# Token routing one loop step sooner, the split of the down weights later, and two slices of the shared layer moved behind the experts

## What was changed

`RANKS_AT` goes from step 14 to step 13, so that every part of the first routing moves one loop step ahead (`best(0)` is done at the end of step 11, since it needs a copy made there). POOL issues one scatter in step 14, two in step 15 and three in step 16, with the small `rstd` operations of the second norm between them; before it was one in step 15 and three in step 16. The four `wd_rest` leave the shared layer's fifth group and are done around and behind the wait for the scatters. Only one slice of the sixth group is done ahead of the experts instead of three, and `shared_out` of the fifth group comes behind the first expert's up product. The first six expert tiles are loaded into a part of the buffer that the raw down weights don't use, so their loads no longer wait for `wd_rest`.

```diff
-    SLICES_AHEAD = 3
+    SLICES_AHEAD = 1
-    RANKS_AT = T - 2
+    RANKS_AT = T - 3
...
-        xs, ys = part(XS_RING, XW), part(YS_RING, D)
+        at[0] = E * D - (XS_RING - XS_BESIDE) * XW - YS_RING * D
+        ys, xs_ring = part(YS_RING, D), part(XS_RING, XW)
...
+        def xs(t):
+
+            return xs_ring[:, (t + XS_RING - XS_BESIDE) % XS_RING, :]
... (SyncE: the loads of the expert tiles)
             sp.wait_ge(S["padded"], 16 * E)
-            sp.wait_ge(S["wd_split"], WD_PARTS)
             for t in range(ET):
+                if t == XS_BESIDE:
+                    sp.wait_ge(S["wd_split"], WD_PARTS)
... (POOL)
-                if t == T - 1:
+                if t == T - 2:
                     pool.wait_ge(S["rows_filled"], 32)
                     stamp_first(0)
                     scatter(0, 0, range(0, 1))
+                if t == T - 1:
+                    scatter(0, 0, range(1, 3))
                 if t == T:
-                    scatter(0, 0, range(1, G4))
+                    scatter(0, 0, range(3, G4))
+                    scatter(1, 0, range(0, 2))
                 if 1 <= t:
                     rstd(t - 1)
...
-            scatter(1, 0)
+            scatter(1, 0, range(2, G4))
... (PE)
-            shared_in(NG_FIRST, range(SLICES_AHEAD - 1))
-            shared_out(NG_FIRST - 1)
-            shared_in(NG_FIRST, (SLICES_AHEAD - 1,))
+            shared_in(NG_FIRST, range(SLICES_AHEAD))
...
             turn_xs(0)
             turn_xs(1)
             expert_in(0)
+            shared_out(NG_FIRST - 1)
             turn_xs(2)
             expert_in(1)
... (DVE, in step(t))
-                if t == RANKS_AT - 2:
-                    best(0)
                 if t == RANKS_AT - 1:
                     choose_first(0)
                     second_best(0)
...
                     logits_read(TURNED_AT.index(t), result_1)
+                if t == RANKS_AT - 2:
+                    best(0)
... (DVE, the fifth group of the shared layer and what follows)
                     shared_h(n)
-                    wd_rest(n - 4 * SJ)
                     offs.append(weights_at(n - 4 * SJ))
...
+            wd_rest(0)
             hs_product(n_ahead)
-            for n in range(n_ahead + 1, n_ahead + SLICES_AHEAD - 1):
+            wd_rest(1)
+            for n in range(n_ahead + 1, n_ahead + SLICES_AHEAD):
                 shared_h(n)
-            hs_rest(n_ahead + SLICES_AHEAD - 2)
+            hs_rest(n_ahead + SLICES_AHEAD - 1)
             dve.wait_ge(S["we_in"], 16 * WE_PARTS)
             for g in range(TG):
                 for c in range(2):
                     dve.wait_ge(scattered[g][c], 16 * G4)
             copy_w_in(0, offs.pop(0))
             copy_w_in(1, offs.pop(0))
-            add_shared((NG_FIRST - 1) * SG)
+            wd_rest(2)
             copy_w_in(2, offs.pop(0))
-            add_shared((NG_FIRST - 1) * SG + 1)
+            wd_rest(3)
             copy_w_in(3, offs.pop(0))
-            hs_product(n_ahead + SLICES_AHEAD - 1)
...
-            hs_rest(n_ahead + SLICES_AHEAD - 1)
+            add_shared((NG_FIRST - 1) * SG)
             expert_h(0)
+            add_shared((NG_FIRST - 1) * SG + 1)
             eh_rest(0)
```

More of the change, by code:

```diff
@@ L18 @@
 XS_RING = 10
+XS_BESIDE = 6
 YS_RING = 4
@@ L76, in build @@
     XW = D + 4
+    BUFS = E * D + XS_BESIDE * XW + 2 * KD * P + 4 * P
     REGION = T * P + P
@@ L116, in build @@
             vo_sb = early_sb("vo_sb", [P, B, KC, D])
+            early_sb("unused_between", [P, BUFS - B * KD * HM - B * KC * D])
             ws_raw = early_sb("ws_raw", [P, KD * 2 * SHID + SJ * D])
@@ L126, in build @@
         wsi_low = sb("wsi_low", [P, KD, 2 * SHID], F32R)
-        expert_bufs = sb("expert_bufs", [P, B * KD * HM + B * KC * D])
+        expert_bufs = sb("expert_bufs", [P, BUFS])
         we_sb = sb("we_sb", [P, E, GU])
@@ L256, in build @@
         wso_raw = probs[:, :, :].rearrange("p a m -> p (a m)")[:, 0:SJ * D].rearrange("p (j d) -> p j d", j=SJ)
-        hp_last = xs[:, 0:SJ, 0:ST]
+        hp_last = xs_ring[:, 0:SJ, 0:ST]
         spare = sg[:, 0, 0:CONST_BLOCKS * (XW - D)].rearrange("p (n c) -> p n c", n=CONST_BLOCKS)
@@ L300, in shared_bank @@
             if m < SLICES_AHEAD:
-                return (quad[:, 1, 0, :], quad[:, 1, 1, :], quad[:, 0, 1, :])[m]
+                return quad[:, 1, m, :]
             return (turned[:, 1 - last, :], turned[:, last, :], quad[:, 0, 0, :], quad[:, 0, 1, :],
                     quad[:, 1, 0, :], quad[:, 1, 1, :])[(m - SLICES_AHEAD) % 6]
+        def xs(t):
+            return xs_ring[:, (t + XS_RING - XS_BESIDE) % XS_RING, :]
         def gu_bank(t):
@@ L359, in load @@
             def load(t, row):
-                sp.dma_start(xs[:, t % XS_RING, :], xs_dram[bass.ds(row, P), :]).then_inc(xs_in[t % XS_RING], 16)
+                sp.dma_start(xs(t), xs_dram[bass.ds(row, P), :]).then_inc(xs_in[t % XS_RING], 16)
             sp.wait_ge(S["experts_set"], 3)
@@ L744, in shared_in @@
                         pe.wait_ge(S["hp_set"], n - 3)
-                    if 0 <= m < 2:
+                    if 0 <= m < SLICES_AHEAD:
                         pe.wait_ge(S["hp_set"], n - 1)
[L747 to L751, removed]
+                    if SLICES_AHEAD <= m < SLICES_AHEAD + 2:
+                        pe.wait_ge(S["xst_set"], last_tile + m - SLICES_AHEAD)
+                    if SLICES_AHEAD + 2 <= m < SLICES_AHEAD + 6:
                         pe.wait_ge(S["eh_set"], ET)
-                    if 9 <= m:
+                    if SLICES_AHEAD + 6 <= m:
                         pe.wait_ge(S["hp_set"], n - 5)
@@ L824, in turn_xs @@
                 for k in range(KD):
-                    last = transpose(turned[:, t % 2, k * P:(k + 1) * P], xs[:, t % XS_RING, k * P:(k + 1) * P], ident[:, :])
+                    last = transpose(turned[:, t % 2, k * P:(k + 1) * P], xs(t)[:, k * P:(k + 1) * P], ident[:, :])
                 last.then_inc(S["xst_in_ps"], 1)
@@ L830, in expert_in @@
                 pe.wait_ge(S["w_in_set"], t + 1)
-                if t == 1:
-                    pe.wait_ge(S["hp_set"], NG_FIRST * SJ + SLICES_AHEAD)
-                if t >= 3:
+                if t < 3:
+                    pe.wait_ge(S["hp_set"], (NG_FIRST - 1) * SJ + t + 1 if t < 2 else NG_FIRST * SJ + SLICES_AHEAD)
+                else:
                     pe.wait_ge(S["eh_set"], t - 2)
@@ L1061, in _ @@
                 shared_silu(n)
+            hs_high(NG_FIRST * SJ + SLICES_AHEAD - 1)
             def xst_out(t):
@@ L1090, in _ @@
             xst_out(1)
-            hs_high(NG_FIRST * SJ + SLICES_AHEAD - 1)
             xst_out(2)
@@ L1484, in _ @@
             copy_w_in(1, offs.pop(0))
-            add_shared((NG_FIRST - 1) * SG)
+            wd_rest(2)
             copy_w_in(2, offs.pop(0))
-            add_shared((NG_FIRST - 1) * SG + 1)
+            wd_rest(3)
             copy_w_in(3, offs.pop(0))
-            hs_product(n_ahead + SLICES_AHEAD - 1)
             def keep_fields(t):
                 dve.wait_ge(xs_in[t % XS_RING], (t // XS_RING + 1) * 16)
-                v.tensor_copy(keep[:, t, :].bitcast(I32), xs[:, t % XS_RING, D:D + 2].bitcast(I32)).then_inc(S["kept"], 1)
+                v.tensor_copy(keep[:, t, :].bitcast(I32), xs(t)[:, D:D + 2].bitcast(I32)).then_inc(S["kept"], 1)
             def expert_h(t):
```

## The program it belongs to

```python
x = x + xattn(layernorm(x), ctx)              # 8 heads, 77 keys
xt = layernorm(x).reshape(-1, 256)
gates = softmax(xt @ Wg.T)                    # 16 experts
scores, inds = top_k(gates, 2); scores = scores / sum(scores)
h = silu(xt @ We_gate[e]) * (xt @ We_up[e])   # 128 wide, only the two chosen experts are needed
y = sum over the two choices of scores * (h @ We_down[e])
shared = silu(xt @ Ws_gate.T) * (xt @ Ws_up.T) @ Ws_down.T   # 512 wide
x = x + y + sigmoid(xt @ Wsg.T) * shared
```

## The kernel as it stood

| | |
|---|---|
| time, median of 3 runs | 254.55 us (254.37 to 254.66) |
| the profiled execution's own time | 255.92 us |
| its span in the profile | 254.4 us |
| PE busy | 243.6 us (96%) |
| DVE busy | 190.0 us (75%) |
| POOL busy | 149.8 us (59%) |
| ACT busy | 143.0 us (56%) |
| chain that ended last, by engine | PE 53%, POOL 16%, DVE 12%, DMA 7%, issue 7% |
| POOL scatters of tokens (L510) | 32, together 33.9 us, mean 1060 ns |

### One profiled run, no edit

The page is one execution under the profiler, slowest core; times in us unless marked ns, Lnnn a source line. Parts: engine busy times, 40 slices in busy tenths (PEclk is TensorE's granted clock), DMA queues, the critical chain, the costliest instruction groups (busy, mean ns, idle before and its releaser), DMA issues.

```text
span 254.4 us, 6301 instructions
## 1 busy us (share of the span) xinstructions
PE 243.6 (96%) x1843; PEld 229.5 (90%) x1843; DVE 190.0 (75%) x551; ACT 143.0 (56%) x390; POOL 149.8 (59%) x190
## 2 busy tenths in 40 slices
PE   7999999999999999999999999799999999999974
PEld 7898998997998998879999998799999999989963
DVE  0798788895775699558978885688888888842994
ACT  2745447575645553853464434688888888853200
POOL 8813779886465434787778850376776776770000
PEclk9999999999999999999999999999999999999999
DMA  6999991000000006999366624687776653325993
GB/s 218 376 379 384 338 236 4 0 3 0 0 3 0 1 2 181 317 377 366 105 190 198 189 84 114 144 268 211 199 214 182 198 179 124 107 91 162 388 350 128
DMA packets 31898, 44.57 MB, mean 175 GB/s; under 512 B 7116, under 2 KB 24729, under 8 KB 31609
## 3 DMA queue, kind: packets, MB, share of 16 engines
q1 hardware_dynamic: 23608, 26.77, 35.6%
q0 software_dynamic: 3792, 10.43, 11.0%
q10 hardware_dynamic: 4464, 6.97, 8.4%
HBM read 27.51 MB, written 18.77 MB: 182 GB/s over the span
## 4 chain that ended last, share of the span: by engine, by line
PE 53%; POOL 16%; DVE 12%; DMA 7%; issue 7%; ACT 2%; SPq 2%; ACTq 0%; POOLq 0%; DVEq 0%
PE quad L838 15%; POOL tokens_by_expert L510 13%; PE result L627 10%; PE quad L602 8%; PE result L847 6%; PE turned L825 4%; PE turned L614 3%; DMA attn_w<-in_wq_t 2%; PE turned L590 2%; DMA rows<-results 2%; DVE probs L1190 2%; POOL results L551 2%; PE turned L783 1%; DMA expert_bufs<-tokens_by_expert 1%; DVE x_all L1532 1%
## 5 line engine op out<-in xcount | busy, mean ns | idle before, releaser
L551 POOL DMA_INDIRECT results<-expert_bufs,keep x47 | 49.7, 1057 | 29.6 <-ACT expert_bufs L1086 28.4
L838 PE MATMUL quad<-expert_bufs,rows 128*128 128x128 f32 x376 | 49.5, 275 | 0.0
L838 PEld LDWEIGHTS quad<-expert_bufs,rows 128*128 128x128 f32 x376 | 45.9, 191 | 0.0
L759 PE MATMUL quad<-x,wsi_high 128*128 128x256 f32 x224 | 40.9, 283 | 0.0
L510 POOL DMA_INDIRECT tokens_by_expert<-rows,pos x32 | 33.9, 1060 | 10.5 <-issue 7.6
L627 PE MATMUL result<-vo_sb,pt_sb 128*128 128x256 f32 (+1 forms) x160 | 37.8, 382 | 0.3 <-DVE x_all L1225 0.2
L759 PEld LDWEIGHTS quad<-x,wsi_high 128*128 128x128 f32 x224 | 34.3, 189 | 0.2
L627 PEld LDWEIGHTS result<-vo_sb,pt_sb 128*128 128x128 f32 (+1 forms) x160 | 29.5, 190 | 4.7 <-issue 0.7
L759 PE MATMUL quad<-x,wsi_low 128*128 128x256 f32 x112 | 31.4, 280 | 0.0
L1454 DVE COPY rows<-we_sb 128x512 f32 x47 | 28.5, 609 | 0.1
L847 PE MATMUL result<-wd_high,x 128*128 x94 | 28.0, 322 | 0.0
(11 more groups left out here) (199 smaller groups left out, 590.1 us busy)
## 6 DMA issues: line engine op xcount, KB each, us to landing
expert_bufs<-tokens_by_expert SPq DMA_DIRECT2D x47, 130.0 KB
we_sb<-in_w_expert ACTq DMA_DIRECT2D x4, 1024.0 KB
tokens_by_expert<-filler SPq DMA_DIRECT2D x1, 3968.0 KB, 23.1
tokens_by_expert<-tokens_by_expert SPq DMA_DIRECT2D x16, 130.0 KB
rows<-in_x_t SPq DMA_DIRECT2D x4, 512.0 KB, 10.8
expert_bufs<-in_w_expert ACTq DMA_DIRECT2D x1, 2048.0 KB, 14.8
rows<-results SPq DMA_DIRECT2D x4, 512.0 KB, 6.9
we_sb<-results SPq DMA_DIRECT2D x4, 512.0 KB, 7.4
```

The source lines that it names most:

```text
L551: pool.indirect_dma_start(results_dram, bass.IndirectOffsetOnAxis(keep[:, t, 0:1].bitcast(U32), 0), ys[:, t % YS_RING, :], None).then_inc( ...
L759: last = mm(shared_bank(n)[:, half * ST:(half + 1) * ST], wsi[a][:, k, c:c + P], x2t_cols(b, k, g * ST, ST), start=(k == 0 and (a, b) == P ...
L838: last = mm(gu_bank(t)[:, part * P:(part + 1) * P], w_in[:, t % W_RING, c:c + P], xst[:, t % 2, k, :], start=(k == 0), stop=(k == KD - 1))
```

## Timing with the edit

Slower: a run takes 1.1% more time than it did.

The change made the kernel slower: 257.79 us (256.55 to 258.35, six runs) against 254.46 us (254.01 to 254.66, six runs) for the kernel before: 3.3 us by the medians, and by the ratio, 1.0107 with a 95% interval of 1.0078 to 1.0135, some 2.7 us.

The account below looks back on a forecast made before the run. PE was taken to bound the kernel almost everywhere. The fifth turn 1.45 us sooner, 2.85 us more work behind the experts and waits of 0.56 and 1.76 us there gave 0.9 us sooner: 253.6 us, range 251.8 to 255.2.

Parts of the forecast that it names:

- the first weight copy: Where the experts begin: `wd_rest(1)` was to hold the first copy of the expert weights until about 152.7 us.
- The sum for PE's arrival: Ahead of the experts: PE reaches the rows sooner by two slices, 2 x 1.4 us, less 1.15 us.
- PE's idle time is all there is to win: Whole kernel: PE bounds almost everywhere; its idle time was about 2.2 us around the first experts, 0.56 and 1.76 behind.
- The residual that comes 0.9 us late in the loop: Loop step 12: `choose_first` and `second_best` replace `best(0)` on DVE, delaying the residual about 0.9 us; PE loses that.
- The whole delay at the end of the loop: End of the loop: the late residual and the last two `rstd`, 1.1 us later, delay PE by 1.15 us together.
- The scatters end 1.5 us sooner through the early routing: Scatters: the first starts about 2.4 us sooner, but `rstd` of tile 13 between them leaves 1.5 us at their end.
- The scatters without the weight split beside them win 2.4 us: Scatters on POOL: those beside `wd_rest` are stretched, one to 1.86 us from 0.97; without it POOL wins about 2.4 us.
- So the rows come 3.9 us sooner: Ahead of the experts: early routing and scatters without `wd_rest` beside them bring the expert rows some 3.9 us sooner.
- The fifth tile turned at 158.9 us: First experts: PE turns the fifth expert tile at 158.9 us instead of 160.38, 1.45 us sooner.
- Two slices more behind the experts fill the waits there: Behind the experts: PE has 2.85 us more work, fills the 0.56 us wait and comes 0.85 us later to the 1.76.
- The step to the end: Behind the experts: DVE's earlier results release PE sooner from the 1.76 us wait, so the end comes 0.9 us sooner.
- The strongest way to slower: Loop step 13: DVE's routing and delayed `rstd` cost PE 2.5 us, experts start no sooner, 255.3 us; chance of slower 0.24.

## Looking back

### Why the prediction was wrong

**The main cause.** The prediction gave 253.6 us, a gain of 0.9 us; measured were 257.79 us, a loss of about 3. The change brings PE to the experts 3.9 us sooner (150.5 us instead of 154.4) but the expert rows only 1.7 us sooner, and it puts PE's 2.9 us of ready work, the down product of the fifth shared group, behind the wait. PE idles 1.84 us for the rows of the first tile and 0.81 us for those of the second, and then runs at half its clock, 1.2 GHz, for over 3 us. With that down product alone put back ahead of the experts the kernel took 254.14 us, 3.65 us less, and was 0.4% faster than the kernel before.

**The step that failed.** The prediction had the rows come 3.9 us sooner and PE only 1.65 us sooner (two slices of 1.4 us less 1.15 us of delay in the loop), so that PE would wait for no row, and only for the first weight copy. It is the other way round: the rows came 1.7 us sooner and PE 3.9. The sum for PE's arrival leaves out the down product, 2.87 us, which the change moves behind the first expert's product as well (2.8 and 2.87 us less the 1.55 measured in the loop, and less 0.3 us by which the two executions differed before, are 3.8); the sum for the rows counts a gain from the early routing that did not come. And what PE does behind a pause was taken at full clock, a term of 1.5 us put at nothing.

**What bounds the kernel.** The prediction said that PE's idle time is all there is to win, and named the places. That held for the idle time (though around the first experts it was 0.51 and 1.42 us before, 1.9 in all and not 2.2): the best variant, with the down product ahead of the experts and the routing at its old step, took 253.45 us and has the least of it, 8.4 us of its span against 10.8 before and 11.3 in the change. But PE's busy time is not fixed either: at half clock it grew by 1.7 us.

**The residual that comes 0.9 us late in the loop.** Right: PE's wait for it is 0.87 us. The whole delay at the end of the loop was put at 1.15 us and is about 1.55 us (112.00 less 110.13, less 0.3 us that the two executions already differed by): a second wait of 0.27 us came in the next step, and the last norm is waited for 0.70 us instead of 0.61.

**The scatters end 1.5 us sooner through the early routing.** This failed. The first scatter came 1.45 us sooner, not 2.4. It was not the positions that it waited for: they were ready at 100.31 us, 0.97 us ahead of it, and in the kernel before 0.67 us ahead. In both kernels it starts 0.94 us after the end of POOL's own small copy into `rows`, and this copy stands in POOL's queue behind the product of the softmax and `rstd`, and ended at 100.34 us. Then a third block of small norm operations between the scatters (0.78 us), a wait of 0.47 us for scatters to land, and a last scatter of the batch stretched to 1.27 us took up the rest: the second batch begins at 126.51 us, before at 126.46. With the routing put back alone the scatters run at nearly the same times (126.50 us, last one at 147.16), and the first load is issued at 149.88 us, 0.56 us sooner than in the change, of which 0.3 us is the earlier difference between the executions. The early routing costs PE about 1.5 us in the loop and buys nothing.

**The scatters without the weight split beside them win 2.4 us.** The mechanism held, and the size nearly: with the routing put back alone, where only the split is gone from beside the scatters, the first scatter of the second batch to the end of the last takes 21.62 us instead of 23.79, 2.2 us less, and the first load is issued 2.3 us sooner than before (149.88 instead of 152.16 us). In the change itself it is 1.9 us (21.93 us): the scatter of 1.86 us is gone, but those of the last group still take 1.02 to 1.11 us. The Trainium skill, "GPSIMD Engine Reference", section "Specifications", says that GpSimd's SBUF interfaces are shared with VectorE and that an instruction of VectorE with two SBUF inputs contends for them; the split is such an instruction, and the trace agrees: 1.86 us for the scatter that started 0.2 us after a split did, 0.97 us for the one before it.

**So the rows come 3.9 us sooner.** They came 1.7 us sooner (150.44 instead of 152.16 us for the first load's issue), all of it from the weight split. How much of the loss this error alone explains is not shown by any run. By an estimate it is small: the first weight copy, which the forecast rightly saw held by the split until 152.7 us, came at 152.95 and ended near 153.4, so with the rows in time the first expert product could have started some 0.6 us before its 154.03.

**The fifth tile turned at 158.9 us.** It was turned at 161.54, 2.6 us later. From the first expert product to the fifth turned tile the changed kernel needs 7.51 us, and 5.98 us (154.39 to 160.37) in the kernel whose idle time is filled with 20 unused matmuls and whose clock stays at 1.00. So 1.5 us of the 2.6 are the half clock, and 1.1 that the first product began later, 154.03 us against the 152.9 that the forecast then implies. At the granted clock of 0.50 the first expert product took 1.29 us instead of 0.89 and the down product 3.99 instead of 2.87. Of these 1.5 us about 1 us shows in the time: with the idle time filled the kernel took 256.84 us. The Trainium skill, "TensorE: Matmul & The Clock Gate", Part 1, says that the throttled state is the default and that activity releases it. The rows agree in that the clock fell behind idle time, rose again while PE was busy, and did not fall where the idle time was filled; which state is the default no run here shows.

**Two slices more behind the experts fill the waits there.** Right in the main: the wait of 0.56 us is gone and that of 1.76 us fell to 0.62. By the forecast's sum nothing was to be left of it, so 0.6 us of its miss lie here. With three slices and the down product put back in front both returned (0.56 and 1.83 us). The step to the end, that DVE's results there come sooner when the experts start sooner, held where they did start sooner: with the down product alone put back, the fifth tile is turned at 157.43 us, 2.95 us sooner than before, and the last down product of the shared layer starts at 245.27, 1.75 us sooner.

**The strongest way to slower** named 2.5 us lost in the loop and 255.3 us. The loop lost about 1.5, and in the change it did not show: with the routing put back alone, PE only waited longer, 3.13 us, for the same rows, and the kernel took 259.46 us, 1.7 us more than the change, at a lower mean clock (0.986 to 0.993); how the rise divides stays open. Where PE does not wait, the loss counts: in the kernels with three slices and the down product in front, routing early costs 256.64 us against 255.11. The two are in series, and the wait hid the loop.

### What to carry to other kernels

When an engine is made to arrive sooner at a wait, place its ready work ahead of the wait, not behind: the same down product, moved up by three lines of code, turned a loss of 1.1% into a gain of 0.4%. Before moving a step forward on one engine, follow it to the next point where all queues meet; here the second batch of scatters began at the same 126.5 us. And undo the parts of a change together as well as singly: the routing's cost could be seen only once the wait was gone.

### What was not expected of the hardware

Idle time of 1.84 and 0.81 us on PE, with only the two transposes of the first tile between, was followed by a granted clock of 0.50 for over 3 us; in the profiled execution of the kernel before, 1.42 us at the same place, and 0.51 us some 5 us ahead of it, were not (clock 1.00 throughout). Not every run of that kernel kept it: in five of its 36 later runs the mean clock was 0.991 to 0.993, and these took 256.19 to 256.77 us, where the medians were 255.12 and 255.95; where the clock fell in them is not recorded. Filling the pauses with matmuls that nobody needs made the kernel faster, 256.84 us against 257.79.
